# Slot 0's weighting moved from GpSimd to ScalarE in the combine of a mixture of experts

**Trace summary.** One profiled execution on the slowest core, in us unless ns is written; L12 is line 12 of the kernel. 1 busy time (PEld: TensorE's weight loads), 2 busy tenths in 40 slices (PEclk: granted clock), 3 DMA queues, 4 the chain that ended last, 5 costly groups with the idle time before them and its releaser, 6 DMA issues.

```text
span 1141.3 us, 27538 instructions
## 1 busy us (share of the span) xinstructions
PE 952.1 (83%) x9069; PEld 717.1 (63%) x9070; DVE 711.0 (62%) x1433; ACT 555.4 (49%) x1186; POOL 738.8 (65%) x1032
## 2 busy tenths in 40 slices
PE   4655899999999999996758897884629999999994
PEld 3344677777777777775334555453428888888883
DVE  6423577777777777775669585955456557553343
ACT  0332466666666666664336463544306454545541
POOL 8489766666666666675237374667669999920495
PEclk9887799999999999998879898887959999999997
DMA  8001133322222232291000000210124555412325
GB/s 298 0 19 52 40 95 91 89 78 85 81 78 78 80 86 78 78 263 42 1 1 1 1 1 1 74 38 5 70 89 133 164 170 156 143 46 62 99 76 168
DMA packets 96411, 91.58 MB, mean 80 GB/s; under 512 B 4593, under 2 KB 89713, under 8 KB 96113
## 3 DMA queue, kind: packets, MB, share of 16 engines
q1 hardware_dynamic: 51824, 46.98, 13.7%
q0 software_dynamic: 7424, 25.17, 6.7%
q10 hardware_dynamic: 37120, 18.88, 6.0%
HBM read 53.79 MB, written 37.22 MB: 80 GB/s over the span
## 4 chain that ended last, share of the span: by engine, by line
PE 62%; POOL 14%; DVE 11%; issue 6%; ACT 5%; DMA 1%; POOLq 0%; DVEq 0%; SPq 0%; ACTq 0%
PE PS L1307 9%; PE PS L803 9%; PE PS L1288 8%; PE PS L1771 6%; PE PS L1800 6%; PE PS L1788 6%; PE PS L1761 5%; PE PS L1815 4%; POOL arena L1088 3%; POOL arena L315 2%; PE PS L901 2%; PE PS L1819 1%; DVE arena L1685 1%; PE PS L820 1%; PE PS L1729 1%
## 5 line engine op out<-in xcount | busy, mean ns | idle before, releaser
L1564 ACT ACTIVATE arena<-PS 128x640 f16<-128x640 f32 x128 | 90.1, 704 | 184.5 <-PE PS L1819 184.5
L803 PE MATMUL PS<-arena 128*128 128x512 f16 (+1 forms) x768 | 150.2, 358 | 16.9 <-POOL arena L315 8.8
L1250 DVE TENSOR_TENSOR arena<-arena 128x1024 f16<-128x1024 f32 x46 | 101.9, 2232 | 95.7 <-ACT arena L1137 95.7
L1666 DVE SCALAR_TENSOR_TENSOR arena<-PS,arena 128x640 f16<-128x640 f32 x128 | 105.4, 824 | 75.0 <-ACT arena L1564 75.0
L1288 PE MATMUL PS<-arena 128*128 x1104 | 124.6, 273 | 10.9 <-issue 10.9
L803 PEld LDWEIGHTS PS<-arena 128*128 128x128 f16 x768 | 78.4, 103 | 83.0 <-POOL arena L315 9.8
L1307 PE MATMUL PS<-arena 128*128 128x256 f16 x1104 | 127.0, 276 | 1.9 <-DVE arena L1204 1.6
L315 POOL TENSOR_TENSOR arena<-arena 128x512 f16<-128x512 f32 (+1 forms) x64 | 85.5, 1353 | 60.2 <-ACT arena L515 28.6
L1288 PEld LDWEIGHTS PS<-arena 128*128 128x128 f16 x1104 | 105.8, 98 | 29.7 <-issue 16.9
L1695 DVE TENSOR_REDUCE arena<-PS 128x2 f32<-128x514 f32 x128 | 88.7, 693 | 55.8 <-PE PS L1788 55.8
L1307 PEld LDWEIGHTS PS<-arena 128*128 x1104 | 106.9, 99 | 18.4 <-issue 4.0
(11 more groups left out here) (237 smaller groups left out, 1836.9 us busy)
## 6 DMA issues: line engine op xcount, KB each, us to landing
routed<-arena ACTq DMA_DIRECT2D x16, 1152.0 KB, 6.1
arena<-in_ctx_t SPq DMA_DIRECT2D x64, 257.0 KB, 2.8
arena<-in_w POOLq DMA_DIRECT2D x16, 1024.0 KB, 6.0
returned<-arena SPq DMA_DIRECT2D x1, 5888.0 KB, 27.3
arena<-routed SPq DMA_DIRECT2D x23, 256.0 KB, 2.8
returned<-arena SPq DMA_DIRECT2D x23, 256.0 KB, 2.2
arena<-in_b SPq DMA_DIRECT2D x23, 128.0 KB, 3.1
arena<-in_w_all SPq DMA_DIRECT2D x1, 2312.0 KB, 12.6
```

The lines of the kernel that those rows point to most:

```text
L803: ins = te.matmul(out, lhs(a), rhs(b), start=n == 0, stop=n == last)
L1250: v.tensor_tensor(hid16[:, par, f, LO], gel[:, f], hid16[:, par, f, HI], ALU.subtract).then_inc(g_lo, 1)
L1666: v.scalar_tensor_tensor(PT[:, LO], PS[:, 6:8].rearrange("p a n -> p (a n)")[:, 0:5 * P], P_SCALE, PT[:, HI], ALU.mult, ALU.subtract).then ...
```

**Starting point.**

| | us |
|---|---|
| time, median of 3 runs (lowest, highest) | 1144.61 (1143.01, 1144.63) |
| the profiled execution's own time | 1143.1 |
| its span | 1141.3 |
| TensorE, VectorE, ScalarE, GpSimd busy | 952.1, 711.0, 555.4, 738.8 |
| GpSimd: slot 0 gathers, from and to | 1066.83 to 1090.37 |
| GpSimd: slot 0 weighted and added, from and to | 1090.41 to 1111.40 |
| VectorE: one f16 half (L1250), GpSimd at rest | 1.23 |

**Reference program.**

```python
gate = softmax(flat_x @ w_gate.T)                    # 2048 tokens, D = 256, 8 experts
topk_scores, topk_idx = top_k(gate, 2)
cw = (one_hot(topk_idx, 8) * topk_scores[..., None]).sum(axis=1)
h = gelu(einsum('td,edh->teh', flat_x, W1) + b1)     # hidden width 1024
y = einsum('teh,ehd->ted', h, W2) + b2
x = x + einsum('ted,te->td', y, cw)
```

**Change tried.** GpSimd issues the gathers of slot 1 directly after those of slot 0. ScalarE multiplies slot 0 by its weights, behind its work on the last expert tile, and GpSimd then only adds the weighted rows.

```diff
             def combine(n, c):
                 tiles = slice(CT * c, CT * (c + 1))
-                pool.wait_ge(gather_in[n][c], CT * 16)
-                for t in range(CT * c, CT * (c + 1)):
-                    k = own.mark(g.tensor_scalar(gathered[:, n, t], gathered[:, n, t], weight[:, n, t:t + 1], 0.0, ALU.mult, ALU.add))
-                pool.wait_ge(pool_step, k)
+                pool.wait_ge(weighted, c + 1)
                 g.tensor_tensor(x_all[:, tiles], x_all[:, tiles], gathered[:, n, tiles], ALU.add).then_inc(first_added, 1)
 
             tiles_stored(0)
             for c in range(NC):
                 gather(0, c)
             for c in range(NC):
-                combine(0, c)
-            for c in range(NC):
                 tiles_stored(c + 1)
                 gather(1, c)
+            for c in range(NC):
+                combine(0, c)
...
             x_hi(0, 0)
             expert_tiles(act, step)
+            for c in range(NC):
+                act.wait_ge(gather_in[0][c], CT * 16)
+                for t in range(CT * c, CT * (c + 1)):
+                    ins = a.activation(gathered[:, 0, t], gathered[:, 0, t], ACT.Copy, scale=weight[:, 0, t:t + 1])
+                ins.then_inc(weighted, 1)
```

More of the change, by code:

```diff
@@ L1000, in perceiver_layer @@
         assert at["yS"] <= ARENA * 4 - NE * 2 * W2_AT * 2
-        (table_ready, region_filled, chunks_in, b1_in, t_ps, x_hi_out, x_lo_out, hid_ps, gel_out, g_hi, g_lo, y_ps, y_out, back_ready, first_added, added, stored, rows_filled) = [
+        (table_ready, region_filled, chunks_in, b1_in, t_ps, x_hi_out, x_lo_out, hid_ps, gel_out, g_hi, g_lo, y_ps, y_out, back_ready, weighted, first_added, added, stored, rows_filled) = [
             sem(n) for n in ("table_ready region_filled chunks_in b1_in t_ps x_hi_out x_lo_out hid_ps gel_out g_hi g_lo y_ps y_out "
-                             "back_ready first_added added stored rows_filled").split()]
+                             "back_ready weighted first_added added stored rows_filled").split()]
         xg_in = [sem("xg_in0"), sem("xg_in1")]
```

**Predicted.** GpSimd's serial tail was taken to end last. Adds to 1127.6 us, sixteen products to 1134.3 and 3.3 of store end the span at 1137.6 to 1138, about 3.5 less; forecast 1141.1 us, range 1138.4 to 1143.4.

**Outcome.** Run time stayed within half a per cent, down by 0.48%.

The changed kernel took 1138.05 us (median of 6 runs, 1137.54 to 1139.82), the kernel before 1143.97 us (6 runs, 1142.81 to 1145.08). The ratio is 0.9952, with a 95% interval of 0.994 to 0.9965: 5.5 us less, between 4.0 and 6.9.

A forecast was written before the change was run, and what follows sets the result against it.

The forecast's parts named there:

- What set the end: Behind the expert matmuls: GpSimd combines slot 0, then issues slot 1's gathers until 1133.1 us; VectorE idles 5.41 us for the last.
- ScalarE's feed: ScalarE weighting slot 0, free at 1116.41 us: at most 1.9 us per four tiles, first chunk weighted at about 1118.
- What would be given back: VectorE's first products, ready at 1125.34 us, wait for GpSimd's fourth add until 1127.6; about 3.5 us gained instead of 6.
- The row that the prediction read it from: Earlier profile: a VectorE operation meeting a GpSimd add took 3.11 us instead of 1.23, about until the add ended.
- The sum: Tail: adds end near 1127.6 us, sixteen products at 1.67 per four end at 1134.3, 3.3 of store, end 1137.6 to 1138.
- The time: Whole changed kernel: 1141.1 us, range 1138.4 to 1143.4; chance of faster by over 0.2% 0.76, within 0.2% 0.17.
- The way to slower: Last chunk needs the last expert tile: gathers end near 1133, four adds follow, about 1150 us; slower by over 0.2%: 0.07.

**Why the prediction was right in its mechanism and short on its size.**

Five points of it can be judged. The tail is here the stretch from the start of VectorE's last expert output to the end of the span, read from one trace of each kernel. In the changed kernel's trace that output starts 1.22 us earlier than before (1123.43 against 1124.65 us), a lead that was there long ahead of the change.

**What set the end.** The prediction said that behind the expert matmuls GpSimd's serial tail ends last: it weighted and added slot 0 before it issued slot 1's gathers, and VectorE idled 5.41 us for the last of these. The measured outcome, 5.5 us less (ratio 0.9952, 0.994 to 0.9965), has this as its main cause: with the gathers issued by 1112.5 us instead of 1133.1, that idle time is 0.0 after, and VectorE's last product ends 8.94 us behind the start of the last expert output instead of 13.32. Both halves are needed for this gain: with the new order alone, the weighting left on GpSimd, the kernel was 1.6 us faster (ratio 0.9986, 0.9976 to 0.9996); with the weighting on ScalarE and the old order it was 14 us slower.

**ScalarE's feed.** At most 1.9 us a chunk was expected, and a first weighted chunk near 1118 us. The first add began 1.77 us after ScalarE's first weighting, at 1116.87 us; with the lead of 1.22 us added, that is 1118.1.

**What would be given back.** The prediction held that VectorE's first product waits for GpSimd's fourth add, since both read two operands from SBUF. It did: 2.39 us instead of 0.47. In a run that left the fourth add out, no product took over 0.477 us and the sixteen were 1.92 us shorter. The price was set too high: 3.5 us less with the exclusion and 6 without it make it 2.5 us, and it was 1.92 us at the products and 1.49 over the tail. The row that the prediction read it from, a VectorE operation of 3.11 us, did not last about until the add's end but 1.08 us beyond it (1096.73 against 1095.65): it waited for the end, and most of its own 1.23 us came behind. Nor is the condition of two operands on both sides what the runs show: with the new order alone, GpSimd's weighting, which reads one tensor and a weight per partition, took 2.00 and 2.49 us for four beside VectorE's products, and 1.83 without them. The Trainium skill, page "SBUF — State Buffer", section "SBUF: two separate sides", calls the port pair shared by the two engines "an **exclusive lock**, not a bandwidth split", taken on VectorE's side also by an operation with two SBUF inputs, against a GpSimd operation that reads SBUF. The traces here agree, with the 2.39 and 0.47 us; that the operands in SBUF are the reason, no run here tests by itself.

**The sum.** The step that was off is the size. The prediction reckoned about 3.5 us less, with the span at 1137.6 to 1138; moved by the 1.22 us, the measured tail ends at 1137.0, and it is 4.28 us shorter. GpSimd's four adds ended 2.73 us behind the start of the last output, where 2.95 were forecast. The larger part is the products: sixteen were priced as four groups of 1.67 us behind the last add, 6.7 us, and took 6.21 (1132.37 - 1126.16). About 0.27 us of that is the unbroken row: sixteen took 6.41 us in the run without the fourth add, about 0.40 each, while each group's 1.67 us counts one product at its full 0.47. The other 0.2 us is the first product, which had begun under the add and was done 0.27 us behind its end. The store behind them was 3.43 us, near the 3.3 taken.

**The time.** 1141.1 us was forecast, 1138.4 to 1143.4 as the range. The median of 1138.05 us lies 0.35 us under it; the measured ratio on the 1144.61 us that the prediction started from gives 1139.1. The tail explains 4.3 us, inside the interval of 4.0 to 6.9. The rest up to 5.5 is not explained by it. The five traces of this case differ by 2.3 us at the start of the last expert output, more than that rest, so it needs no cause in the change, but none is excluded either. The way to slower, a last chunk that needs the last expert tile, did not come about: the last gather was issued at 1111.57 us, while the last two tiles' stores were issued at 1118.91 and 1124.15. (The 1125.4 us that the prediction calls stored is the issue of that store; such stores took about 2.3 us to land.)

**What to carry to other kernels.**

An engine works off its queue in order, so what stands ahead of a transfer in that queue delays it as a dependence would: with the weighting on ScalarE and the adds still ahead of the gathers, GpSimd idled 27.69 us while sixteen gathers stood queued behind, and the kernel was 14 us slower. Put the issues of transfers first and the arithmetic that can wait behind them. Then look at what the moved arithmetic will meet: here most of the gain came only when the part that could go to a third engine went there. With all of it left on GpSimd, two of its adds stood among VectorE's last sixteen products, which took 11.70 us instead of 8.33. Measure a tail from a landmark just ahead of the change to the end, not by the difference of two spans.

**What the runs showed of the hardware that was not expected.**

From 40 us on, long ahead of the change, the same code ran 1.7 us apart. The timeline of TensorE in the kernel before, then in the changed kernel:

```profile
40.62 4.46 PE L1751 MATMUL PS<-arena 128*128 128x512 f16 x12 [0.25 <-DVE arena L1648]
```

```profile
40.60 2.76 PE L1753 MATMUL PS<-arena 128*128 128x512 f16 x12 [0.48 <-DVE arena L1650]
```

The windows view of both, TensorE alone (stretch, length, busy time and instructions, granted clock, DMA share, GB/s), the kernel before first:

```profile
39.00:42.00 3.00, 2.75 (x11) 0.50 0.00 0
42.00:45.00 3.00, 3.00 (x11) 0.65 0.00 0
```

```profile
39.00:42.00 3.00, 2.52 (x14) 0.87 0.00 0
42.00:45.00 3.00, 3.00 (x20) 1.00 0.00 0
```

The granted clock stood at 0.50, its level of 1.2 GHz, into the stretch from 42 us in one and had risen to 2.4 GHz before 42 us in the other. TensorE had idled about 7 us in both before its matmuls at 36 us (7.29 and 7.72). The same twelve matmuls took 2.76, 4.88 and 3.26 us with the new order alone, the weighting on ScalarE alone and the fourth add left out. So when the clock rises after a pause differs between traces whose code there is the same. Why it differs is open.

Over the five traces the last expert output started between 1123.43 and 1125.72 us, and the rise at 40 us is only a part of that. The run without the fourth add was 1.2 us ahead of the kernel before at 55 us and 1.0 us behind it at the last expert output. Part of what it lost lies at a second rise: a row of 96 matmuls at 548 and 549 us, behind another pause of 6.7 us, took 21.41 us in it and 20.40 in the kernel before, with a granted clock of 0.63 and 0.73 in the stretch from 550 to 555 us. A change of a few tenths of a per cent has to be read past such shifts.

The issue of a gather takes longer beside VectorE as well. It takes GpSimd 0.95 us as a rule, and 1.88 us at 1092.57 us of the changed kernel:

```profile
1092.41 1.23 DVE L1252 TENSOR_TENSOR arena<-arena 128x1024 f16<-128x1024 f32 x1 [0.96 <-ACT arena L1134]
1092.57 1.88 POOL L1088 DMA_INDIRECT arena<-returned,arena  x1 [0.30 <-issue]
```

The gather began while VectorE's subtraction ran, and here GpSimd's issue was the one to grow, not the subtraction with its usual 1.23 us. All eight gathers of the changed kernel that began under such a subtraction took 1.56 to 1.97 us, the other 24 took 0.94 to 1.07. It cost nothing in this tail: the gathers were issued by 1112.5 us, and GpSimd then waited until 1116.87 for ScalarE.
